# 34 products of a tile of ones on TensorE, a mask spread through another bank, and a new order on every engine

### Which function is being tuned?

```python
# layer 0: masked attention whose scores are weighted by the adjacency
sim = ((x @ W0) @ x.T) * adj
x = layernorm(x + softmax(where(mask, sim, -1e30)) @ x)
# layer 1
x = layernorm(x + adj @ (x @ W1) + b1)
# layer 2: two convolutions (1 and 17 taps) with batch norm, messages, a GRU
h = relu(bn1(conv1(x.T)))
x_conv = relu(bn2(conv2(h)) + x.T).T
s = x @ w_se.T + b_se
A = exp(-squared_distances(s)) * adj
x_nmp = A @ relu(x @ w_msg.T + b_msg)
x = layernorm(x + gru(concat(x_conv, x_nmp), x))
# layer 3
norm_adj = adj * d_inv_sqrt[:, None] * d_inv_sqrt[None, :]
x = layernorm(x + relu(norm_adj @ (x @ W3.T + b3)))
```

### Which lines change?

Four things change together. (1) VectorE fills a tile of ones (it lies in `conv_lo`, which is first used much later) and TensorE multiplies it by itself: `spin(n)` issues n products of 128x128 by 128x256 in fp32r into the bank `ps_n`, whose result nobody reads. In TensorE's list 32 such products stand ahead of `interp(0, 2)`, with the first two masks' spreads among them, and two more stand ahead of `scores(4, 8)`. (2) The mask of the third group goes through bank `ps_3` instead of `ps_n`, and `centred_weights`, which writes `ps_3`, waits for the masks' copies. (3) The second, third and fourth masks are copied by ScalarE, and the third and fourth spread by TensorE, later than before. (4) The stage lists of all four engines are written anew; the stages themselves stay as they are.

```diff
@@
+        ones = conv_lo[:, 0:3 * P]
@@
         def mask_bank(g):
-            return (ps_2, ps_h, ps_n, ps_z)[g]
+            return (ps_2, ps_h, ps_3, ps_z)[g]
@@
+            def spin(n):
+
+                pe.wait_ge(s_ones_in, 1)
+                for _ in range(n):
+                    pe.matmul(ps_n[:, 0:2 * P], ones[:, 0:P], ones[:, P:3 * P], start=True, stop=True)
@@ centred_weights
                 pe.wait_ge(s_centre, 1)
+                pe.wait_ge(s_mask, GROUPS)
@@ vector
+            def fill_ones():
+                dve.memset(ones.bitcast(F32), 1.0).then_inc(s_ones_in, 1)
@@ TensorE's list: its beginning
-            spread_mask(0); spread_mask(1); spread_mask(2); interp(0, 2); interp(2, 4); scores(0, 2); scores(2, 4)
-            turn_prob(0, 2); spread_mask(3); attend(0, 2); turn_prob(2, 4); attend(2, 4); spread_rows(); aggregate(0, 2)
-            aggregate(2, 4); weigh1(0, 2); weigh1(2, 4); interp(4, 8); centred_weights(); scores(4, 8); turn_x2(0)
-            interp(8, 12); conv1(0); scores(8, 12); turn_prob(4, 8); message(0); attend(4, 8); taps(0, 0, 4)
-            taps(0, 4, 6); turn_prob(8, 12); turn_v(0); taps(0, 6, 10); attend(8, 12); distance(0); taps(0, 10, 16)
...
+            spin(12); spin(2); spin(2); spin(2); spin(2); spin(2); spread_mask(0); spin(2); spread_mask(1); spin(2)
+            spin(1); spin(1); spin(1); spin(1); spin(1); spin(1); interp(0, 2); interp(2, 4); scores(0, 2); scores(2, 4)
+            spread_rows(); turn_prob(0, 2); attend(0, 2); turn_prob(2, 4); attend(2, 4); spread_mask(2); spread_mask(3)
+            aggregate(0, 2); aggregate(2, 4); weigh1(0, 2); weigh1(2, 4); interp(4, 8); spin(1); spin(1); scores(4, 8)
+            turn_x2(0); centred_weights(); interp(8, 12); conv1(0); scores(8, 12); message(0); taps(0, 0, 4)
+            turn_prob(4, 8); taps(0, 4, 6); turn_v(0); attend(4, 8); taps(0, 6, 10); distance(0); turn_prob(8, 12)
...
@@ TensorE's list: its end
-            weigh3(8, 12); pass_messages(3); gates_x(12, 14); aggregate3(8, 12); gates_nmp(12, 14); gates_x(14, 16)
-            gates_conv(12, 14); gates_nmp(14, 16); gates_conv(14, 16); aggregate_bias(14, 15); weigh3(12, 14)
-            turn_y(12, 14); turn_y(14, 16); weigh3(14, 16); aggregate_bias(15, 16); aggregate3(12, 14)
-            aggregate3(14, 15); aggregate3(15, 16)
+            taps(3, 16, 20); distance(3); taps(3, 20, 26); pass_messages(3); weigh3(8, 12); gates_x(12, 14)
+            aggregate3(8, 12); gates_nmp(12, 14); gates_conv(12, 14); gates_x(14, 16); gates_nmp(14, 16)
+            gates_conv(14, 16); turn_y(12, 14); turn_y(14, 16); weigh3(12, 14); weigh3(14, 16); aggregate_bias(15, 16)
+            aggregate_bias(14, 15); aggregate3(12, 14); aggregate3(14, 15); aggregate3(15, 16)
@@ ScalarE's list: its beginning
-            fetch(); take_mask(0); take_mask(1); take_inter(0, 2); take_inter(2, 4); take_mask(2); exps(0, 2)
-            take_probT(0, 2); exps(2, 4); take_probT(2, 4); high_parts(CONV1); high_parts(EVEN_A); high_parts(EVEN_B)
-            high_parts(ODD_A); take_mask(3); take_rows(); take_agg(0, 2); take_agg(2, 4); take_inter(4, 8); take_x2T(0)
...
+            fetch(); take_mask(0); take_inter(0, 2); take_inter(2, 4); exps(0, 2); take_probT(0, 2); exps(2, 4)
+            take_probT(2, 4); take_mask(1); take_mask(2); high_parts(CONV1); high_parts(EVEN_A); high_parts(EVEN_B)
+            take_mask(3); take_rows(); high_parts(ODD_A); take_agg(0, 2); take_agg(2, 4); high_parts(ODD_B)
+            take_inter(4, 8); take_x2T(0); high_parts(SUM_A); take_inter(8, 12); take_h1(0); high_parts(SUM_B)
...
@@ VectorE's list: its beginning
-            masked_keys(); degrees(0); logits(0, 2); logits(2, 4); residual0(0, 2); residual0(2, 4); moments(0, 0, 2)
-            low_parts(CONV1); moments(0, 2, 4); centre_matrix(); norm0(0, 2); norm0(2, 4); degrees(1); residual1(0, 2)
-            residual1(2, 4); moments(1, 0, 2); moments(1, 2, 4); take_centred(); norm1(0, 2); norm1(2, 4); logits(4, 8)
...
+            fill_ones(); masked_keys(); logits(0, 2); logits(2, 4); residual0(0, 2); residual0(2, 4); moments(0, 0, 2)
+            moments(0, 2, 4); norm0(0, 2); norm0(2, 4); low_parts(CONV1); residual1(0, 2); residual1(2, 4)
+            moments(1, 0, 2); moments(1, 2, 4); centre_matrix(); norm1(0, 2); norm1(2, 4); logits(4, 8); low_x2T(0)
+            low_parts(EVEN_A); low_parts(EVEN_B); low_h1(0); take_emb(0); degrees(0); bias_msg(0); sum_h1(0)
...
@@ GpSimd's list: its beginning
-            low_parts(SUM_A); root(0, 4, 8); shift_mean(0, 4, 8); low_parts(SUM_B); low_parts(GATES_A); bias_x1(4, 8)
-            root(0, 8, 12); low_sum(0); low_parts(GATES_B); low_parts(GATES_C); shift_mean(0, 8, 12); root(1, 4, 8)
...
+            low_parts(SUM_A); low_parts(SUM_B); root(0, 4, 8); shift_mean(0, 4, 8); low_parts(GATES_A)
+            low_parts(GATES_B); low_sum(0); bias_x1(4, 8); low_parts(GATES_C); root(0, 8, 12); shift_mean(0, 8, 12)
...
```

More of the change, by code:

```diff
@@ L234, in four_gnn_layers @@
         s_mask_in, s_rows_in, s_w_se = sem("s_mask_in"), sem("s_rows_in"), sem("s_w_se")
+        s_ones_in = sem("s_ones_in")
         s_one_row, s_mask_bits, s_maskps, s_rowsps = sem("s_one_row"), sem("s_mask_bits"), sem("s_maskps"), sem("s_rowsps")
@@ new lines, in _ @@
+            taps(0, 10, 16); attend(8, 12); pass_messages(0); aggregate(4, 8); interp(12, 16); weigh1(4, 8)
+            taps(0, 16, 26); gates_x(0, 4); scores(12, 16); turn_x2(1); gates_nmp(0, 4); conv1(1); aggregate(8, 12)
+            gates_conv(0, 4); weigh1(8, 12); taps(1, 0, 2); turn_prob(12, 16); message(1); taps(1, 2, 4); taps(1, 4, 12)
+            turn_y(0, 4); attend(12, 16); turn_v(1); taps(1, 12, 18); distance(1); taps(1, 18, 22); taps(1, 22, 26)
+            pass_messages(1); gates_x(4, 8); turn_x2(2); gates_nmp(4, 8); gates_conv(4, 8); aggregate(12, 16); conv1(2)
@@ new lines, in _ @@
+            weigh3(0, 4); weigh1(12, 16); message(2); aggregate3(0, 4); taps(2, 0, 6); taps(2, 6, 10); turn_v(2)
+            taps(2, 10, 12); turn_y(4, 8); distance(2); taps(2, 12, 16); taps(2, 16, 20); pass_messages(2)
+            taps(2, 20, 26); turn_x2(3); weigh3(4, 8); gates_x(8, 12); conv1(3); aggregate3(4, 8); gates_nmp(8, 12)
+            gates_conv(8, 12); taps(3, 0, 4); taps(3, 4, 8); message(3); taps(3, 8, 16); turn_y(8, 12); turn_v(3)
+            taps(3, 16, 20); distance(3); taps(3, 20, 26); pass_messages(3); weigh3(8, 12); gates_x(12, 14)
@@ L852, in norm3 @@
                 apply(3, x4, res3, a, b, s_x4)
-            fetch(); take_mask(0); take_mask(1); take_inter(0, 2); take_inter(2, 4); take_mask(2); exps(0, 2)
-            take_probT(0, 2); exps(2, 4); take_probT(2, 4); high_parts(CONV1); high_parts(EVEN_A); high_parts(EVEN_B)
-            high_parts(ODD_A); take_mask(3); take_rows(); take_agg(0, 2); take_agg(2, 4); take_inter(4, 8); take_x2T(0)
-            take_inter(8, 12); exps(4, 8); take_h1(0); take_probT(4, 8); high_parts(ODD_B); high_parts(SUM_A)
@@ L859, in _ @@
[L859 to L868, removed]
@@ L869, in _ @@
-            take_gh(14, 16); gate_z(12, 14); gate_r(12, 14); gate_r(14, 16); gate_n(12, 14); gate_z(14, 16)
-            gate_n(14, 16); norm3(8, 12); norm2(12, 14); scale_last(15); relu_last(12, 14); norm2(14, 16)
-            relu_last(14, 15); relu_last(15, 16)
+            fetch(); take_mask(0); take_inter(0, 2); take_inter(2, 4); exps(0, 2); take_probT(0, 2); exps(2, 4)
+            take_probT(2, 4); take_mask(1); take_mask(2); high_parts(CONV1); high_parts(EVEN_A); high_parts(EVEN_B)
+            take_mask(3); take_rows(); high_parts(ODD_A); take_agg(0, 2); take_agg(2, 4); high_parts(ODD_B)
@@ new lines, in _ @@
+            take_inter(4, 8); take_x2T(0); high_parts(SUM_A); take_inter(8, 12); take_h1(0); high_parts(SUM_B)
+            high_parts(GATES_A); exps(4, 8); take_probT(4, 8); take_v(0); exps(8, 12); shift_x2T(0); take_probT(8, 12)
+            take_near(0); relu_msg(0); high_parts(GATES_B); high_parts(GATES_C); norm0(4, 8); take_sum(0)
+            take_agg(4, 8); take_nmp(0); take_q(0); take_inter(12, 16); norm0(8, 12); norm1(4, 8); take_gh(0, 4)
+            conv_high(0); take_x2T(1); shift_x2T(1); take_h1(1); take_agg(8, 12); gate_r(0, 4); exps(12, 16)
@@ new lines, in _ @@
+            take_probT(12, 16); gate_z(0, 4); gate_n(0, 4); take_sum(1); relu_msg(1); take_v(1); take_near(1); take_q(1)
+            norm1(8, 12); take_nmp(1); norm2(0, 4); take_gh(4, 8); conv_high(1); norm0(12, 16); take_x2T(2)
+            gate_r(4, 8); shift_x2T(2); take_agg(12, 16); take_h1(2); take_sum(2); gate_z(4, 8); relu_msg(2)
+            gate_n(4, 8); take_v(2); take_near(2); norm1(12, 16); take_q(2); take_nmp(2); norm2(4, 8); take_x2T(3)
+            norm3(0, 4); take_gh(8, 12); conv_high(2); shift_x2T(3); take_h1(3); take_sum(3); gate_r(8, 12)
@@ L873, in _ @@
+            gate_z(8, 12); gate_n(8, 12); take_v(3); take_q(3); take_near(3); relu_msg(3); norm2(8, 12); conv_high(3)
```

(56 more changed lines are left out.)

### What did one profiled run look like?

The page is one execution under the profiler, slowest core; times in us unless marked ns, Lnnn a source line. Parts: engine busy times, 40 slices in busy tenths (PEclk is TensorE's granted clock), DMA queues, the critical chain, the costliest instruction groups (busy, mean ns, idle before and its releaser), DMA issues. The chain is left out here.

```text
span 144.1 us, 2705 instructions; the slowest of 8 cores (141.5 to 144.1 us)
## 1 busy us (share of the span) xinstructions
PE 124.3 (86%) x809; PEld 109.9 (76%) x809; DVE 92.7 (64%) x331; ACT 81.5 (57%) x191; POOL 80.9 (56%) x149
## 2 busy tenths in 40 slices
PE   0496859989999999999999998999999999987520
PEld 0284438568989988999998897999789999976310
DVE  2223685799875908659685479673569736588473
ACT  3335721399893499940669861658972078365330
POOL 8260068405999988438674178669050895470612
PEclk9999999999999999999999999999999999998555
DMA  2899996000000000000000000000100001001002
GB/s 52 182 266 319 329 351 250 5 0 0 7 2 0 0 5 0 0 7 0 0 0 0 0 5 0 0 0 9 73 0 0 0 0 45 34 0 48 27 0 73
DMA packets 2466, 7.52 MB, mean 52 GB/s; under 512 B 530, under 2 KB 915, under 8 KB 1939
## 3 DMA queue, kind: packets, MB, share of 16 engines
q1 hardware_dynamic: 2304, 7.34, 16.1%
q10 hardware_dynamic: 148, 0.02, 0.1%
HBM read 6.31 MB, written 1.05 MB: 51 GB/s over the span
## 5 line engine op out<-in xcount | busy, mean ns | idle before, releaser
L1227 POOL TENSOR_TENSOR rstd<-var,half 128x4 f32<-128x4 f32 (+1 forms) x20 | 19.0, 953 | 21.8 <-DVE var L911 21.5
L407 PE MATMUL ps_n<-h_hi,w_hi 128*128 128x256 f32 x72 | 21.4, 298 | 0.2
L409 PE MATMUL ps_n<-h_hi,w_lo 128*128 128x256 f32 x72 | 20.5, 285 | 0.0
L408 PE MATMUL ps_n<-h_lo,w_hi 128*128 128x256 f32 x72 | 20.5, 285 | 0.0
L820 ACT ACTIVATE x<-res,shift,rstd 128x128 f32<-128x128 f32 x36 | 14.7, 488 | 1.8 <-POOL shift L1238 1.8
L407 PEld LDWEIGHTS ps_n<-h_hi,w_hi 128*128 128x128 f32 x72 | 13.6, 189 | 0.7 <-issue 0.5
L408 PEld LDWEIGHTS ps_n<-h_lo,w_hi 128*128 128x128 f32 x72 | 13.6, 189 | 0.1
L409 PEld LDWEIGHTS ps_n<-h_hi,w_lo 128*128 128x128 f32 x72 | 13.6, 189 | 0.0
L895 DVE BATCH_NORM_STATS2 stats<-res 128x6 f32<-128x128 f32 x48 | 10.8, 282 | 1.8 <-POOL res L1311 1.4
L1274 POOL TENSOR_TENSOR s_sq<-right 128x12 f32<-128x12 f32 x4 | 2.0, 493 | 15.8 <-DVE right L1014 15.8
L407 PE MATMUL ps_r<-h_hi,w_hi 128*128 128x264 f32 x32 | 9.5, 296 | 0.0
(11 more groups left out here) (279 smaller groups left out, 401.5 us busy)
## 6 DMA issues: line engine op xcount, KB each, us to landing
inputs<-in_inputs SPq DMA_DIRECT2D x3, 1024.0 KB, 15.7
staging<-in_conv SPq DMA_DIRECT2D x1, 1152.0 KB, 12.5
out<-x SPq DMA_DIRECT2D x3, 256.0 KB, 2.0
staging<-in_gates SPq DMA_DIRECT2D x1, 576.0 KB, 14.0
inputs<-in_inputs SPq DMA_DIRECT2D x1, 512.0 KB, 5.9
inputs<-in_inputs SPq DMA_DIRECT2D x2, 256.0 KB, 9.7
matrices<-in_matrices SPq DMA_DIRECT2D x1, 256.0 KB, 10.0
out<-x SPq DMA_DIRECT2D x2, 128.0 KB, 1.7
```

The lines of the kernel that those rows point to most:

```text
L407: pe.matmul(ps, wh, hi, start=start, stop=False)
L408: pe.matmul(ps, wh, lo, start=False, stop=False)
L409: return pe.matmul(ps, wl, hi, start=False, stop=stop)
L1227: pool.tensor_tensor(rstd[i][:, c], var[i][:, c], half[:, 0:b - a], ALU.pow).then_inc(s_rstd[i], 1)
```

### How long did it take before?

| what | before |
|---|---|
| time, median of 3 runs | 145.53 us (145.41 to 145.92) |
| profiled execution | 145.96 us |
| its span, slowest core (all cores) | 144.1 us (141.5 to 144.1) |
| TensorE busy | 124.3 us, 86% of the span |
| VectorE busy | 92.7 us, 64% |
| ScalarE busy | 81.5 us, 57% |
| GpSimd busy | 80.9 us, 56% |
| granted TensorE clock, mean of the slowest core | 0.958 |

### What was predicted before the run?

The prediction took TensorE to bound the middle, so gains ahead of its steady stretch count nearly fully: 1.3 + 0.5 + 1.2 - 0.7 = 2.3 us, plus 0.1 us in the last stage. It forecast 143.1 us, range 141.8 to 144.9 us.

### Did it help?

Slower: a run takes 3.1% more time than it did.

The changed kernel took 151.59 us (median of 5 runs, 149.34 to 157.55) against 145.53 us (145.22 to 145.92) before. The ratio is 1.031, with a 95% interval of 1.026 to 1.036. Ratios leave out executions that lie over 1.5% above their kernel's fastest or in which one die lags at a lower clock; here these are the three longest, which raise the median, so the ratio rests on 149.34 and 150.88 us. The time of the profiled execution was 149.34 us, and the spans of its cores were 145.0 to 147.5 us.

A forecast was written before the change was run, and what follows sets the result against it.

The forecast's parts named there:

- TensorE is busy 19.93 of 20 us in the middle: 40 to 60 us: TensorE bounds the middle, so time before or after its steady stretch adds to the total nearly one for one.
- The ones end near 7 us: Start of the kernel: 32 products of ones with two masks take some 8 us at half speed, half that at full.
- strongest way to the other side: Fast level not reached or lost between 14 and 20 us; ones end over 1 us late; 146.2 us; chance of slower 0.08.
- The first gain of the ones, about 1 us: Projection and first scores: about 1 us gained, largely swallowed by the matrices' load, which the first transposes await at 12.13 us.
- 1.3 and 0.5 us come behind it: Transposes and attention up to the aggregates: 1.3 us from TensorE at full speed, 0.5 us from VectorE work put off until after norm0.
- 1.2 us more between the aggregates and the convolutions, less 0.7: Ahead of the steady stretch: 1.2 us from aggregates, first-weight products and projection; ScalarE copies and missing filler take back about 0.7 us.
- The ones bring the fast level before the features land: Start of the kernel: ones keep TensorE busy from about 1 us, bringing full speed where it worked at about half speed.
- The tail: Last stage: TensorE, busy 3.29 of 5 us, waits on the other engines; its new order was counted as 0.1 us.

### Why was the prediction wrong?

The prediction said 143.1 us, faster; the kernel became 3.1% slower (151.59 us median against 145.53). The main cause of the loss is the new order of the stages between the start of the first group's convolutions and that of the second's. With the new order alone, without any product of ones, the kernel took 150.19 us, the same ratio of 1.031 to the kernel before as the whole change. With the softmax stages of that stretch put back near their old places, on ScalarE, VectorE and TensorE, and still no ones, it took 146.57 us. About 1 us of the new order stays there; the other changes that this kernel keeps, the third mask's bank among them, were not tried alone. The ones are a second cost, on few cores, and it is told below.

- **"TensorE is busy 19.93 of 20 us in the middle, so what comes before adds nearly one for one."** This is the step that failed. It took the steady stretch as given and put the loss in it at nothing, although the change wrote its order anew too. Between the starts of the first two groups' convolutions the slowest core needed 31.6 us instead of 26.2. ScalarE's new list puts the exponentials of the second group behind the copy of the first convolution's result and copies of high parts: they start 3.6 us after the convolution's start instead of 0.2 us. VectorE's new list reaches the third group's logits 5.4 us after it (33.00 - 27.61) instead of 2.3 us, and there they collide with GpSimd's work. And TensorE's new list has taken the transposes and attention that filled this time before from in front of the taps. In the 5.4 us that were lost are a wait of TensorE of 2.23 us for the third group's exponentials, one of 0.35 us, about 2.3 us from a granted clock that fell to 0.5 right behind the long wait (cores whose clock stayed at 1.00 needed 29.2 to 29.3 us), and 0.5 us that no row names. How the loss splits between the three engines' lists was not tried.
- **Part of that wait is a collision.** The third group's four mask-and-minimum instructions took 1.1 to 1.35 us each beside four long instructions of GpSimd, against 0.29 us without them. The Trainium skill, "SBUF — State Buffer", section "Who interferes with whom", says that a VectorE instruction with two SBUF inputs contends with a GpSimd instruction that reads SBUF, as its second input comes through the shared read interface. The trace agrees: behind the first of them VectorE advances one instruction per 1.28 us, which is GpSimd's pace. What the collision alone costs is open. With those logits moved ahead of the embeddings, the instructions were back at 0.29 us, but VectorE stood 1.89 us for the second group's exponentials, since it reuses their logits' buffer, and TensorE waited 3.2 us for another product of that chain; from one start to the other it was still 29.9 us on seven cores, and the kernel took 152.08 us. No run took the collision away without delaying something else.
- **The ones end near 7 us, if the fast level comes midway.** Where it did come midway, the products of ones and the masks' products among them ended near 8 us, and the projection started at 7.8 to 8.5 us on the eight cores, against 6.1 to 7.8 before. On a few cores (one of eight in each of two traces) it came only after 13 us. There the ones and the masks' spreads last until past 10 us, while the features are there near 7.2. With the ones alone added to the kernel before, it took 149.18 us, with seven cores at 142.5 to 142.9 us and one at 146.6 in the profiled execution; with 12 ones instead of 32 it took 145.68 us. The prediction gave a late end of the ones as its strongest way to the other side, with 146.2 us, which is too little; it read the speed from one core, where the time is that of the slowest of eight. In the new order such a core is behind as well: with the logits moved ahead it had 150.0 us, and the other seven cores 145.7 to 147.3. The profiled execution of the changed kernel, at 149.34 us, has no such core, so its loss comes from the order; whether the long cores of its other executions (148.7 to 149.8 us in three of them) are of this kind was not traced.
- **The first gain of the ones, about 1 us, is swallowed by the load of the matrices; 1.3 and 0.5 us come behind it.** Little was gained up to the first transposes: they start at 11.3 to 12.0 us on the eight cores, and at 10.7 to 12.3 before. But the load held them up only on the core that the prediction read. On the seven others before, and on all eight after, what came last was the exponentials (waits of 0.84 to 1.06 and of 0.40 us). The aggregates start at 18.1 instead of 18.9 us by the medians of the eight cores, so 0.8 us and not 1.8 came. With the new order and no ones they start at 19.6 us, so the 0.5 us from VectorE's order did not come, and the ones gave about 1.5 us, near the 1.3 us of the sum.
- **1.2 us more between the aggregates and the convolutions, less 0.7.** This did not come. TensorE is mostly idle between 14 and 18 us on the slowest core (1.51 of 4 us busy); there the granted clock fell on six of the eight cores (to 0.50 in part or all of that stretch), and the first aggregates run at half speed on these as before (1.19 to 1.20 us for four, and 0.82 and 0.95 us on the two others). From the aggregates to the start of the first convolution it is 9.1 to 9.5 us, and it was 9.3 to 9.4 before.
- **The ones bring the fast level before the features land.** The Trainium skill, "TensorE: Matmul & The Clock Gate", Part 1, "What's actually happening", says that the default state is throttled and activity releases the throttle. The ordinary cores agree: the four products of the first scores took 0.71 us behind the ones, 1.06 us without. The late core does not fit it so simply, as over 11 us of unbroken products were spent at half speed.
- **The tail.** The 0.1 us for its new order was small enough not to matter, and it did not show: from the second group's first convolution to the end the medians of the eight cores are 88.3 us before and 88.5 after.

### What carries over to other kernels?

When an order is written anew, look for the work that TensorE used to do while the slower chain ran, and for the buffer reuse behind each stage: here, with the logits moved ahead, exponentials that start over three microseconds late on ScalarE stopped VectorE, GpSimd and TensorE in turn. A wait on TensorE in the steady stretch can be paid twice, if the clock falls behind it (29.3 us became up to 31.6), but it need not be. Filler that only warms the clock has to be short enough to end before the real data lands even at half speed, on the worst of eight cores and not on the one in view.

### What did the runs show of the hardware that was not expected?

- The fast level of TensorE can come very late under unbroken work: by about 6 us on seven cores and only after 13 us on the eighth, in the same execution of the same program. Two traces show it: the kernel before with the ones, and the changed kernel with the logits moved ahead. The granted clock is recorded as 1.00 from 0 to 14 us on that late core (the view by stretches), while its products have the durations of half speed (eight products of 256 columns in 2.08 us, against 1.22 us on an ordinary core). The record is also 1.00 from 14 to 24 us on three cores of the kernel before whose aggregates ran at half speed (1.19 to 1.20 us for four). So early in the kernel the durations tell the clock, and the record does not. Why a core is late was not found.
- The same wait of 2.2 to 2.3 us was followed by a fall of the clock to 0.5 on five cores and by none on three, in one execution; on the three the same work took 29.2 to 29.3 us, on the others up to 31.6. With the logits moved ahead, a longer wait of 3.2 us was followed by no fall on seven of the eight cores (29.9 us between the marks). So the length of the wait alone does not decide it, and what does is open.
- Four mask-and-minimum instructions of VectorE beside GpSimd's long subtractions took up to 4.7 times their time (1.35 against 0.29 us).
